# Row maxima of an attention stage: combined on VectorE, with the bias of the exponential as one GpSimd operation

## The chip, the cores and the metric

The kernel is one program on one core of a Trainium2 chip. The metric is the device time of one execution in microseconds (us). Before the change the median of three runs was 1572.13 us (1569.23 to 1573.56). The engines are called PE (TensorE matmuls, with its weight loads as PEld), DVE (VectorE), ACT (ScalarE), POOL (GpSimd) and SP (SyncE, which issues most transfers).

## What is computed

The reference is a stack of four residual layers over x (8 x 256 x 512): a WKV mixer, a ternary feed-forward layer, a cross attention, and a gated ternary feed-forward layer. The change lies in the cross attention. Cut to what matters:

```
q = fq_sym((x @ Wq + bq) / sqrt(32), per head row)      # integers times a step QS
k, v = fq_sym(...)                                      # 2048 keys, 16 heads of 32
attn = softmax(q @ k.T)
attn = fq_unsigned(attn)     # s = max(attn row) / 255;  round(attn / s) in 0..255
out  = attn @ v
```

The largest probability of a row becomes 255, so the kernel needs no division before rounding: with integer scores SS and the row's step QS it takes exp(QS * SS - QS * max(SS) + ln 255), writes it as uint8 (which rounds), and has the row's total from the same instruction. For that, ScalarE needs a bias column per head: NQ * max + ln 255, with NQ = -QS.

## The kernel before

There are 16 row tiles q of 128 query rows (`NT`), and 16 heads h. A pair (q, h) is a **unit**, u = 16 q + h, and there are 256. Each engine runs its own program over the units in the same order, and semaphores tie them together. Most of it is a rolled loop over q with the 16 heads written out.

For each unit:

- PE (`scores`, L1171 to L1180) multiplies QT by KT into the PSUM tile pS, in two halves of 1024 keys, two matmuls each. A half of pS is written again only when DVE has read the one of the unit before (`maxed`, L1175).
- DVE (L1245 to L1252) reads each half once: it copies it to SS in SBUF (1024 columns, fp32) and puts its row maximum into `top[:, h, half]`. Such an instruction is followed by a short one that writes the accumulator out. Before half 0 it waits for the exponential of four units before, because SS is a ring of 4 (`RING`, L1250).
- POOL (L1296 to L1300) combines the two maxima and multiplies by NQ in one instruction on a 128 x 1 column (L1297), waits for itself (`scaled`), and adds ln 255 in a second one (L1300), which sets `biased`.
- ACT (L1342) waits for `biased` and takes the exponential of 2048 columns into E as uint8, with the total of the row.
- SP (L1158) transposes E as pairs of bytes into EP by DMA, once `exped` is there and POOL has unpacked that slot's old content.
- POOL (L1308), three units late (`UNPACK_LAG`), unpacks EP to fp16 in ET: a cast of 128 x 2048. In POOL's program of a unit it stands behind the two column operations.
- PE (`weigh`, L1182), seven units late (`LAG`), multiplies ET by VI: 16 narrow matmuls in two groups of eight, one behind each half of the scores.

Once per row tile there is more. POOL copies the tile's 16 steps to NQ at h = 0 (L1294) and adds the bias of the projection to X (L1313). DVE divides eight heads by their totals twice, at h = 7 and h = 15 (L1260, L1264), and adds the projected result to X at h = 15 (L1274). PE transposes the result at h = 8 and 9 (L1220) and projects it at h = 11 to 14 (L1202, fp32). ACT scales the transposed result behind the exponential of h = 7 (L1352).

The function `behind(q, h, lag)` gives the unit that lies `lag` units before (q, h), or nothing where there is none. `hold` on POOL is a wait followed by a count on a semaphore of its own.

Of the kernel before, what the change touches and what calls it, by code (L numbers as in the profile page):

```python
# [21 lines left out]
ALU = mybir.AluOpType  # L22
# [20 lines left out]
def live(n):  # L43

    return not isinstance(n, int) or 0 <= n < NT


def later(n, k):

    return not isinstance(n, int) or n >= k  # L50
# [53 lines left out]
def row_tile(t, n):  # L104

    return t[:, bass.ds(n, 1), :].rearrange("p a d -> p (a d)")
# [965 lines left out]
LN255 = float(np.log(255.0))  # L1072
# [6 lines left out]
def attention(nc, g, Wp, bp, q_scratch, w_scratch):  # L1079
# [10 lines left out]
    with ExitStack() as ctx:  # L1090
# [9 lines left out]
        top = t.sb("top", [P, HEADS, 2])  # L1100
        nbias = t.sb("nbias", [P, HEADS, 2])
        total, inv = t.sb("total", [P, HEADS]), t.sb("inv", [P, HEADS])
        NQS, NQ = t.sb("NQS", [P, NT, HEADS]), t.sb("NQ", [P, HEADS])
# [10 lines left out]
        scored, maxed, scaled, biased, exped, unpacked, weighed = (  # L1114
            t.sem(k) for k in ("scored", "maxed", "scaled", "biased", "exped", "unpacked", "weighed"))
# [6 lines left out]
        def over_row_tiles(eng, body):  # L1122


            for h in range(HEADS):
                body(0, h)
            with eng.Fori(1, NT) as q:
                for h in range(HEADS):
                    body(q, h)
            for h in range(HEADS):  # L1130
                body(NT, h)

        def behind(q, h, lag):

            if h < lag:
                q, h = q - 1, h + HEADS
            return (q, h - lag) if live(q) else None

        unit = lambda q, h: q * HEADS + h

        @block.sync
        def _(sp):
            sp.dma_start(bpg[:], bp.rearrange("(a n) -> a n", a=1).broadcast_to([P, D])).then_inc(b_in, 16)

            def hold(semaphore, value):

                sp.wait_ge(semaphore, value)
                sp.sem_inc(waited, 1)

            sp.dma_start(wp[:], Wp).then_inc(w_in, 16)  # L1150

            def body(q, h):
                if live(q):
                    u = unit(q, h)
                    hold(exped, u + 1)
                    if later(q, 1) or h >= RING:
                        hold(unpacked, u - RING + 1)
                    sp.dma_start_transpose(EP[:, h % RING], E[:, h % RING].bitcast(U16)).then_inc(ep_in[h % RING], 16)  # L1158
            for h in range(HEADS):
                body(0, h)  # L1160
            with sp.Fori(1, NT) as q:
                for h in range(HEADS):
                    body(q, h)

            sp.wait_ge(scored, 2 * NT * HEADS)
            sp.dma_start(g.W1[:, 0:SLICES * HID1], w_scratch.rearrange("p k n -> p (k n)")).then_inc(next_in, 16)
            sp.wait_ge(next_in, 16)
# [59 lines left out]
        @block.vector  # L1227
        def _(dve):
            dve.wait_ge(b_in, 16)
            nc.vector.tensor_scalar(bpg[:], bpg[:], g.gate[:, 1:2], None, ALU.mult).then_inc(nqs, 1)  # L1230
            nc.vector.tensor_scalar(NQS[:], g.QS[:], -1.0, None, ALU.mult).then_inc(nqs, 1)

            def statistics(tiles):

                for m in tiles:
                    dve.wait_ge(gained, m + 1)
                    nc.vector.bn_stats(g.stats[:, m, :], g.X[:, m, :]).then_inc(stats, 1)

            def body(q, h):
                if isinstance(q, int) and q == NT and h in (LAG, LAG + 4 + DC):  # L1240
                    statistics(range(NT - 3) if h == LAG else range(NT - 3, NT - 1))
                    if h > LAG:
                        dve.wait_ge(stats, NT - 1)
                        ln_vector(dve)
                for half in range(2):  # L1245
                    if live(q):
                        u = unit(q, h)
                        dve.wait_ge(scored, 2 * u + half + 1)
                        if half == 0 and (later(q, 1) or h >= RING):
                            dve.wait_ge(exped, u - RING + 1)  # L1250
                        nc.vector.tensor_scalar(SS[:, h % RING, half * HALF:(half + 1) * HALF], pS[:, half, :], 1.0, None,  # L1251
                                                ALU.mult, ALU.max, accum_out=top[:, h, half:half + 1]).then_inc(maxed, 1)  # L1252

                for part, at in ((0, 7 + LAG + 1), (1, LAG)):
                    m = q if part == 0 else q - 1
                    if h == at and live(m):
                        r = 2 * m + part
                        lo = 8 * part
                        dve.wait_ge(weighed, unit(m, 8 * part + 7) + 1)
                        nc.vector.reciprocal(inv[:, lo:lo + 8], total[:, lo:lo + 8]).then_inc(inverted, 1)  # L1260
                        dve.wait_ge(inverted, r + 1)
                        if later(m, 1):
                            dve.wait_ge(o_turned, m)
                        nc.vector.tensor_tensor(  # L1264
                            ON[:, lo * HD:(lo + 8) * HD].rearrange("p (h d) -> p h d", h=8),
                            pO[:, part, 0:8 * HD].rearrange("p (h d) -> p h d", h=8),
                            inv[:, lo:lo + 8].rearrange("p (h o) -> p h o", o=1).broadcast_to([P, 8, HD]),
                            ALU.mult).then_inc(normed, 1)
                done = q - 1
                if h == LAG + 4 + DC and live(done):  # L1270
                    xt = row_tile(g.X, done)
                    dve.wait_ge(projected, done + 1)
                    dve.wait_ge(x_biased, done + 1)
                    nc.vector.scalar_tensor_tensor(out=xt, in0=pP[:], scalar=g.gate[:, 1:2], in1=xt, op0=ALU.mult,  # L1274
                                                   op1=ALU.add).then_inc(gained, 1)
            over_row_tiles(dve, body)
            statistics([NT - 1])
            dve.wait_ge(stats, NT)
            dve.wait_ge(ln_ready, 1)

        @block.gpsimd
        def _(pool):
            pool.wait_ge(nqs, 2)

            def hold(semaphore, value):

                pool.wait_ge(semaphore, value)
                pool.sem_inc(held, 1)

            def body(q, h):  # L1290
                if live(q):
                    u = unit(q, h)
                    if h == 0:
                        nc.gpsimd.tensor_copy(NQ[:], row_tile(NQS, q)).then_inc(unit_in, 1)  # L1294
                        hold(unit_in, q + 1)
                    hold(maxed, 2 * u + 2)  # L1296
                    nc.gpsimd.tensor_scalar(nbias[:, h, 0:1], top[:, h, 0:1], top[:, h, 1:2], NQ[:, h:h + 1], ALU.max,  # L1297
                                            ALU.mult).then_inc(scaled, 1)
                    hold(scaled, u + 1)
                    nc.gpsimd.tensor_scalar(nbias[:, h, 1:2], nbias[:, h, 0:1], LN255, None, ALU.add).then_inc(biased, 1)  # L1300
                late = behind(q, h, UNPACK_LAG)
                if late:
                    r = late[1] % RING
                    v = unit(*late)
                    hold(ep_in[r], (v - r) * 4 + 16)
                    if later(late[0], 1) or late[1] >= RING:
                        hold(weighed, v - RING + 1)
                    nc.gpsimd.tensor_copy(ET[:, r], EP[:, r].bitcast(U8).rearrange("p c (q b) -> p c b q", b=2)).then_inc(unpacked, 1)  # L1308
                if live(q):
                    if h == 0:  # L1310

                        xt = row_tile(g.X, q)
                        nc.gpsimd.tensor_tensor(xt, xt, bpg[:], ALU.add).then_inc(x_biased, 1)  # L1313
            over_row_tiles(pool, body)
            g.before.clear()

# [311 lines left out]
```

## Time and profile before

| | us |
|---|---|
| median of three runs | 1572.13 |
| the profiled execution | 1566.57 |
| its span in the profile | 1564.8 |
| PE, DVE, ACT, POOL busy | 1124.1, 1155.7, 956.9, 786.1 |

The span is the time from the first to the last instruction of the profiled execution; the execution's own time is 1.8 us more. Busy time counts the instructions on data, so an engine that is held by a semaphore is idle. The attention stage is the stretch from about 567 us to 1315 us, nearly half of the span. Other stages share nothing with the change but the chip. Times in a timeline are microseconds from the start of the span; durations of single instructions in listings are nanoseconds.

### The profile page before, as it was taken

How to read it: one execution, taken by the hardware profiler on the slowest of the kernel's cores; microseconds unless marked ns; L12 is line 12 of the kernel's file. 1: busy time of each engine (PE TensorE's matmuls, PEld its weight loads, DVE VectorE, ACT ScalarE, POOL GpSimd, SP SyncE). 2: the span in 40 equal slices, each digit the busy share in tenths (PEclk: the TensorE clock that was granted, in tenths of full speed). 3: DMA queues.
4: the chain of work that ended last, by engine and by line, in shares of the span. 5: the costliest groups of instructions: out<-in, count | busy, mean ns of one | idle time of the engine just before them, and what ended most of it. 6: DMA issues, size and time to landing. Idle time of an engine off the chain costs nothing. (4 is left out here: it accounts for less than half of the span.)

```text
span 1564.8 us, 26213 instructions
## 1 busy us (share of the span) xinstructions
PE 1124.1 (72%) x7536; PEld 532.7 (34%) x7536; DVE 1155.7 (74%) x1984; ACT 956.9 (61%) x1042; POOL 786.1 (50%) x919
## 2 busy tenths in 40 slices
PE   1222378959978946777777777777777775999997
PEld 0111133324434403333333333333333332444443
DVE  6999688936667858889898888889888886333332
ACT  4776276842223657787777778777777873443332
POOL 2444000002325038898988889888988993000000
PEclk9999999989988958888878888878888886999999
DMA  8100373455544965555555555555545545324332
GB/s 347 42 27 14 99 200 97 131 162 124 111 101 89 253 172 103 110 102 104 103 102 104 100 107 102 107 101 104 103 98 107 104 97 152 76 70 90 96 93 74
DMA packets 474694, 175.09 MB, mean 112 GB/s; under 512 B 444448, under 2 KB 464928, under 8 KB 473504
## 3 DMA queue, kind: packets, MB, share of 16 engines
q1 hardware_dynamic: 461984, 153.28, 44.0%
q10 hardware_dynamic: 10944, 12.72, 2.4%
q0 software_dynamic: 1728, 8.65, 1.8%
q8 instruction: 16, 0.26, 0.1%
q14 instruction: 22, 0.18, 0.0%
HBM read 47.59 MB, written 16.91 MB: 41 GB/s over the span
## 5 line engine op out<-in xcount | busy, mean ns | idle before, releaser
L1251 DVE TENSOR_SCALAR_CACHE_REDUCE at_SS<-at_pS 128x1024 f32<-128x1024 f32 x512 | 603.6, 1222 | 97.0 <-ACT at_E L1342 51.7
L1342 ACT ACTIVATE at_E<-at_SS,at_nbias,QS 128x2048 uint8<-128x2048 f32 x256 | 536.9, 2097 | 161.0 <-POOL at_nbias L1300 160.8
L1308 POOL CAST at_ET<-at_EP 128x2048 f16<-128x2048 uint8 x256 | 484.0, 1891 | 18.6 <-issue 2.0
L1178 PE MATMUL at_pS<-KT,at_QT 128*128 128x512 bf16 x1024 | 371.6, 451 | 124.0 <-DVE at_SS L1251 100.8
L1190 PEld LDWEIGHTS at_pO<-VI,at_ET 128*128 128x128 f16 x4096 | 177.2, 101 | 265.2 <-POOL at_ET L1308 134.3
L1190 PE MATMUL at_pO<-VI,at_ET 128*128 128x32 f16 x4096 | 189.5, 181 | 67.7 <-POOL at_ET L1308 66.5
L1447 PE MATMUL f_pG<-KT,f_XT 128*128 128x512 f16 (+1 forms) x768 | 156.6, 364 | 11.4 <-DMA f_XT<-f_XP 9.9
L1178 PEld LDWEIGHTS at_pS<-KT,at_QT 128*128 128x128 bf16 x1024 | 73.1, 104 | 209.8 <-DVE at_SS L1251 151.4
L802 PE MATMUL kv_pKV<-kv_wkv,kv_CT 128*128 128x512 f32 x256 | 113.3, 602 | 12.4 <-DMA kv_CT<-in_ctx_cols 12.3
L1447 PEld LDWEIGHTS f_pG<-KT,f_XT 128*128 128x128 f16 x768 | 75.4, 98 | 92.4 <-DMA f_XT<-f_XP 11.1
L1519 DVE TENSOR_TENSOR f_HF<-f_SG,f_pG 128x1408 f32<-128x1408 f32 x16 | 25.9, 1621 | 106.8 <-ACT f_SG L1482 106.8
L1297 POOL TENSOR_SCALAR at_nbias<-at_top,at_NQ 128x1 f32<-128x1 f32 x256 | 97.4, 381 | 12.0 <-DVE at_SS L1251 10.4
L1202 PE MATMUL at_pP<-at_wp,at_OT 128*128 128x512 f32 x128 | 85.0, 756 | 17.0 <-issue 17.0
L283 POOL TENSOR_TENSOR wkv_W<-wkv_W,wkv_C 128x512 f32<-128x512 f32 x32 | 52.5, 1662 | 72.5 <-ACT wkv_W L358 72.5
L570 PE MATMUL f_pH<-W,f_XT 128*128 128x512 f16 x256 | 65.7, 416 | 25.1 <-DMA f_XT<-f_XQ 22.9
L1300 POOL TENSOR_SCALAR at_nbias<-at_nbias 128x1 f32<-128x1 f32 x256 | 56.9, 222 | 49.9 <-POOL at_nbias L1297 49.9
L802 PEld LDWEIGHTS kv_pKV<-kv_wkv,kv_CT 128*128 128x128 f32 x256 | 48.5, 193 | 76.8 <-issue 61.5
L386 PE MATMUL wkv_pT<-ident,wkv_EK 128*128 128x128 f32 x64 | 15.7, 427 | 80.3 <-ACT wkv_EK L336 80.3
L1482 ACT ACTIVATE f_SG<-f_pG 128x1408 f32<-128x1408 f32 x16 | 21.5, 1344 | 74.3 <-PE f_pG L1447 74.3
L579 PE MATMUL f_pO<-W,f_HT 128*128 128x512 f16 x256 | 59.5, 387 | 10.1 <-DMA f_HT<-f_HQ 8.9
L957 PE MATMUL qr_pQ<-wq,qr_XT 128*128 128x512 f32 x128 | 59.8, 612 | 0.0
L842 POOL TENSOR_TENSOR kv_KR<-kv_KI,pieces 128x512 f32<-128x512 f32 x16 | 18.5, 1155 | 78.5 <-ACT pieces L818 78.5
(202 smaller groups left out, 1431.1 us busy)
## 6 DMA issues: line engine op xcount, KB each, us to landing
f_raw<-in_w POOLq DMA_DIRECT2D x12, 704.0 KB, 4.6
wkv_rawW<-in_w SPq DMA_DIRECT2D x2, 4096.0 KB, 18.7
q_scratch<-qr_QT SPq DMA_DIRECT2D x16, 512.0 KB, 3.1
at_QT<-q_scratch ACTq DMA_DIRECT2D x64, 128.0 KB, 2.9
w_scratch<-f_tern ACTq DMA_DIRECT2D x12, 352.0 KB, 2.3
KT<-w_scratch SPq DMA_DIRECT2D x1, 4224.0 KB, 12.8
X<-in_x SPq DMA_DIRECT2D x4, 1024.0 KB, 7.8
wkv_C<-in_ctx_cols SPq DMA_DIRECT2D x8, 512.0 KB, 4.1
```

Source lines behind the costliest of these rows:

```text
L570: ins = nc.tensor.matmul(pH[:, 512 * w:512 * w + 512], XT[:, i, c, :], W1[:, c, 512 * w:512 * w + 512], start=(c == 0), stop=(c == DC - 1))
L579: ins = nc.tensor.matmul(pO[:, i, :], HT[:, i, c, :], W2[:, c, :], start=(c == 0), stop=(c == HC - 1))
L802: ins = nc.tensor.matmul(pKV[:, i, half * D:half * D + D], CT[:, j, c, :], wkv[:, c, half * D:half * D + D], start=(c == 0), stop=(c == DC ...
L957: ins = nc.tensor.matmul(pQ[:, i, :], XT[:, i, c, :], v.wq[:, c, :], start=(c == 0), stop=(c == DC - 1))
L1178: ins = nc.tensor.matmul(pS[:, half, 512 * w:512 * w + 512], QT[:, h, :], g.KT[:, h, lo:lo + 512], start=True, stop=True)
L1190: ins = nc.tensor.matmul(o, ET[:, h % RING, k // 2, k % 2, :], g.VI[:, k, h * HD:(h + 1) * HD], start=(k == 0), stop=(k == NT - 1))
L1202: ins = nc.tensor.matmul(pP[:], OT[:, step, :], wp[:, step, :], start=(step == 0), stop=(step == DC - 1))
L1251: nc.vector.tensor_scalar(SS[:, h % RING, half * HALF:(half + 1) * HALF], pS[:, half, :], 1.0, None, ALU.mult, ALU.max, accum_out=top[:, h ...
L1297: nc.gpsimd.tensor_scalar(nbias[:, h, 0:1], top[:, h, 0:1], top[:, h, 1:2], NQ[:, h:h + 1], ALU.max, ALU.mult).then_inc(scaled, 1)
L1308: nc.gpsimd.tensor_copy(ET[:, r], EP[:, r].bitcast(U8).rearrange("p c (q b) -> p c b q", b=2)).then_inc(unpacked, 1)
L1342: nc.scalar.activation(E[:, h % RING].rearrange("p (c q b) -> p c b q", b=2, q=P), SS[:, h % RING, :].rearrange("p (c b q) -> p c b q", b= ...
L1447: ins = nc.tensor.matmul(pG[:, which, lo:lo + width], XT[:, i, k, :], w[:, k % DC, at:at + width], start=(k == 0), stop=(k == 2 * DC - 1))
```

## The change

The maximum of the two halves becomes a DVE instruction on a 128 x 1 column, whose two inputs are columns of `top` in SBUF and whose output is `nbias[:, h, 0:1]`. It is issued one unit late: the maximum of unit u - 1 stands in DVE's program between the two halves of unit u. POOL then makes the bias in one instruction, times NQ plus ln 255, for which it waits on DVE's `scaled`. At the start of a tile POOL waits for its own last bias operation before it overwrites NQ.

```diff
@@ DVE @@
             def body(q, h):
+                before = behind(q, h, 1)
...
                         nc.vector.tensor_scalar(SS[:, h % RING, half * HALF:(half + 1) * HALF], pS[:, half, :], 1.0, None,
                                                 ALU.mult, ALU.max, accum_out=top[:, h, half:half + 1]).then_inc(maxed, 1)
+                    if half == 0 and before:
+
+                        hb = before[1]
+                        dve.wait_ge(maxed, 2 * unit(*before) + 2)
+                        nc.vector.tensor_tensor(nbias[:, hb, 0:1], top[:, hb, 0:1], top[:, hb, 1:2], ALU.max).then_inc(scaled, 1)
@@ POOL @@
                     if h == 0:
+                        if later(q, 1):
+                            hold(biased, u)
                         nc.gpsimd.tensor_copy(NQ[:], row_tile(NQS, q)).then_inc(unit_in, 1)
                         hold(unit_in, q + 1)
-                    hold(maxed, 2 * u + 2)
-                    nc.gpsimd.tensor_scalar(nbias[:, h, 0:1], top[:, h, 0:1], top[:, h, 1:2], NQ[:, h:h + 1], ALU.max,
-                                            ALU.mult).then_inc(scaled, 1)
                     hold(scaled, u + 1)
-                    nc.gpsimd.tensor_scalar(nbias[:, h, 1:2], nbias[:, h, 0:1], LN255, None, ALU.add).then_inc(biased, 1)
+                    nc.gpsimd.tensor_scalar(nbias[:, h, 1:2], nbias[:, h, 0:1], NQ[:, h:h + 1], LN255, ALU.mult,
+                                            ALU.add).then_inc(biased, 1)
```

## Rows read from the trace of the kernel before

**Rows 1.** One window of the attention stage: busy us per engine (instructions), PEclk, DMA share, GB/s

```profile
900.00:1000.00 100.00, 73.60 (x729) 35.93 (x730) 86.80 (x154) 78.67 (x79) 89.90 (x111) 0.86 0.53 104
```

**Rows 2.** Waits of 600 to 1250 us: engine, line, releaser, us, times, longest

```profile
ACT at_E L1342 <- POOL at_nbias L1300: 139.7, 214, 1.7
...
DVE at_SS L1251 <- ACT at_E L1342: 48.3, 91, 1.6
...
DVE at_SS L1251 <- PE at_pS L1178: 38.1, 25, 2.7
```

**Rows 3.** Timeline of POOL, one unit: start us, us, engine, line, operation

```profile
905.74 0.38 POOL L1297 TENSOR_SCALAR at_nbias<-at_top,at_NQ 128x1 f32<-128x1 f32 x1
906.32 0.22 POOL L1300 TENSOR_SCALAR at_nbias<-at_nbias 128x1 f32<-128x1 f32 x1 [0.20 <-POOL at_nbias L1297]
906.61 1.89 POOL L1308 CAST at_ET<-at_EP 128x2048 f16<-128x2048 uint8 x1
908.48 0.38 POOL L1297 TENSOR_SCALAR at_nbias<-at_top,at_NQ 128x1 f32<-128x1 f32 x1
```

**Rows 4.** Instructions of one line, the copy at each tile's start; then one in time

```profile
L1294 POOL COPY at_NQ<-at_NQS x16: 197/198/198, 567.0 to 1253.1; 128x16 f32 x15, 128x16 f32<-128x16 f32 x1
...
933.08 0.20 POOL L1294 COPY at_NQ<-at_NQS 128x16 f32 x1
933.66 0.38 POOL L1297 TENSOR_SCALAR at_nbias<-at_top,at_NQ 128x1 f32<-128x1 f32 x1 [0.38 <-POOL at_NQ L1294]
```

**Rows 5.** Timeline of DVE, end of a row tile

```profile
926.22 1.22 DVE L1251 TENSOR_SCALAR_CACHE_REDUCE at_SS<-at_pS 128x1024 f32<-128x1024 f32 x1
927.36 0.08 DVE L1251 DVE_READ_ACCUMULATOR at_SS<-at_pS 128x1 f32 x1
927.36 0.20 DVE L1260 RECIPROCAL at_inv<-at_total 128x8 f32<-128x8 f32 x1
927.59 0.42 DVE L1264 TENSOR_TENSOR at_ON<-at_pO,at_inv 128x256 f32<-128x256 f32 x1
927.94 0.74 DVE L1274 SCALAR_TENSOR_TENSOR X<-at_pP,gate,X 128x512 f32 x1
928.59 1.21 DVE L1251 TENSOR_SCALAR_CACHE_REDUCE at_SS<-at_pS 128x1024 f32<-128x1024 f32 x1
```

**Rows 6.** Timeline of the last layer's start: two narrow DVE operations in a row

```profile
1323.70 0.15 DVE L175 TENSOR_TENSOR f_ln_tmp<-stats 128x1 f32<-128x1 f32 x1
1323.88 0.15 DVE L176 TENSOR_SCALAR f_ln_tmp<-f_ln_tmp 128x1 f32<-128x1 f32 x1
```

**Rows 7.** Timeline of attention's start, POOL just released by DVE

```profile
574.57 0.08 DVE L1251 DVE_READ_ACCUMULATOR at_SS<-at_pS 128x1 f32 x1
...
574.86 0.38 POOL L1297 TENSOR_SCALAR at_nbias<-at_top,at_NQ 128x1 f32<-128x1 f32 x1 [1.57 <-DVE at_SS L1251]
```

**Rows 8.** One line of the first layer (ns min/median/max); then both engines in time

```profile
L461 DVE TENSOR_TENSOR wkv_ND<-wkv_ND,wkv_R x16: 673/1666/1753, 43.2 to 165.4; 128x512 f32<-128x512 f32 x16
...
97.48 3.03 POOL L283 TENSOR_TENSOR wkv_W<-wkv_W,wkv_C 128x512 f32<-128x512 f32 x2 [6.81 <-ACT wkv_W L358]
98.07 1.41 DVE L454 SCALAR_TENSOR_TENSOR X<-wkv_pY,gate,X 128x512 f32 x2
99.39 1.66 DVE L461 TENSOR_TENSOR wkv_ND<-wkv_ND,wkv_R 128x512 f32<-128x512 f32 x1
```

**Rows 9.** A narrow DVE operation of the query stage, ns min/median/max

```profile
L1052 DVE TENSOR_SCALAR qr_qs<-qr_qs x16: 174/175/1037, 479.1 to 548.5; 128x16 f32<-128x16 f32 x16
```

**Rows 10.** Timeline of PE, first projection of a tile, then one at full clock

```profile
912.71 2.04 PE L1202 MATMUL at_pP<-at_wp,at_OT 128*128 128x512 f32 x2 [1.06 <-issue]
...
919.90 1.10 PE L1202 MATMUL at_pP<-at_wp,at_OT 128*128 128x512 f32 x2
...
922.35 1.10 PE L1202 MATMUL at_pP<-at_wp,at_OT 128*128 128x512 f32 x2
```

**Rows 11.** Timeline of POOL, the addition to X

```profile
936.47 1.27 POOL L1313 TENSOR_TENSOR X<-X,at_bpg 128x512 f32 x1
```

## The prediction

> **What bounds the kernel now.** First the windows of busy time: in a stretch of 100 us of the attention stage POOL is busy for 89.90, DVE for 86.80, ACT for 78.67 and PE for 73.60, at a granted TensorE clock of 0.86 [rows 1]. So two engines are candidates. The list of waits separates them: ACT waits for POOL's bias column in 214 units, 139.7 us together, and DVE waits 48.3 us for ACT, which means that DVE had run ahead until its ring of four was full [rows 2]. POOL's timeline shows the bound itself. It repeats from 905.74 to 908.48, that is 2.74 us per unit, with no idle time but the 0.20 that it waits for its own first column operation [rows 3]. The copy that opens a row tile confirms it over the whole stage: 16 copies from 567.0 to 1253.1, so 45.74 us per tile [rows 4], against 16 x 2.74 = 43.8 for the units, the rest being the copy and the addition to X [rows 4, 11]. POOL sets the stage's length.
>
> POOL's unit splits into 0.58 from the first column operation to the second, 0.29 from there to the cast, and 1.87 from the cast to the next unit [rows 3].
>
> **What the change removes.** The first column operation on POOL (0.38) and the wait of 0.20 behind it go. The second one stays, with a column for its factor. Its price isn't in the trace: 0.22 with one constant, 0.38 with two columns [rows 3]. I take 0.30, the middle, since it has one of each, and keep 0.22 and 0.38. With 0.07 to the cast (0.29 less 0.22), POOL's own work per unit becomes 0.30 + 0.07 + 1.87 = 2.24.
>
> **What it adds on DVE.** One instruction on a 128 x 1 column per unit. DVE's halves follow each other 1.14 to 1.15 apart (926.22 to 927.36) [rows 5], so 2.29 per unit. A narrow operation takes 0.15 [rows 6], and the next wide one starts some 0.08 before the end of a preceding one (927.94 + 0.74 against 928.59) [rows 5]. That gives 0.07; between 0.05 and 0.18, the spacing of two that wait for each other [rows 6], I take 0.10. Its wait on `maxed` costs nothing: the value is that of the unit before, whose last accumulator was written before half 0 began. So DVE alone would need 2.39 per unit. It also has 1.23 per tile at h = 15 (927.36 to 928.59) and 0.58 at h = 7, the same pair without the addition to X [rows 5]: 1.81.
>
> If the two engines only exchanged semaphores, the ring would hide the rest, and DVE would be the bound: 16 x 2.39 + 1.81 = 40.1 per tile, plus what PE makes it wait. That is the rival called *free* below. I don't forecast it, for the following reason.
>
> **Where the two engines meet.** The new DVE instruction reads two tensors in SBUF, and POOL's cast reads SBUF for 1.89 of every unit. In the first layer, a DVE operation with two inputs in SBUF (L461) takes 0.67 at best and 1.67 in the median [rows 8]. One of them starts at 99.39 while POOL's pair of operations runs until 97.48 + 3.03 = 100.51, and ends at 101.05. So it did its 0.53 us of streaming after POOL had ended. The pair ahead of it (L454) has one input in PSUM, runs in the same stretch, and takes 0.70 each [rows 8]. Width is no protection: a 128 x 16 operation takes 0.17 in the median and 1.04 once, while POOL was busy [rows 9]. No row shows a cast as the other party, so the price lies between nothing and the full remainder of a cast. I take the full remainder, as the rows with a POOL operation on SBUF inputs show it.
>
> The Trainium skill, "SBUF — State Buffer", section "Who interferes with whom", says that a DVE instruction with two SBUF inputs contends with a GpSimd instruction that reads SBUF, and that whoever issues first has the shared ports for its whole instruction. By that rule the cast counts like any other; without it the sum would be that of *free*. For L461 the trace agrees, with 1.67 against 0.67 [rows 8].
>
> **The chain that follows.** The maximum of u - 1 releases POOL's bias operation, the cast follows it in POOL's program, and DVE is ready for the next maximum 2.3 to 2.4 later, while that cast still runs. The maximum then waits for the end of the cast. This is a closed loop of both engines with no ring in it:
>
> - cast's end to the maximum's end: 0.02 (the stream starts at once, as at 100.51)
> - to POOL's start: 0.21, as 574.65 to 574.86 [rows 7]
> - bias operation and gap: 0.37
> - cast: 1.89 [rows 3]
>
> Sum 2.49 per unit, above DVE's own 2.39, so DVE idles for some 0.1 within it. In a tile that is 39.8. On top of it, because nothing buffers any longer:
>
> - the copy to NQ, with its wait, takes 0.58 until the next operation [rows 4], of which 0.23 runs beside the maximum: 0.35
> - the addition to X takes 1.27, less 0.03 of overlap and the same 0.21 [rows 11]: 1.03
> - DVE's 1.81, less the idle 0.1 in each of two places: 1.6
> - PE: DVE waited 38.1 us for it in 14.2 tiles [rows 2], 2.7 per tile. Of this 1.06 is PE waiting for ACT's scaled transposes before the first projection [rows 10]. That wait ends, since ACT no longer lags four units. I take 1.3 for the rest, with 0.5 and 3 as ends.
>
> Together 44.1 per tile against 45.74: 1.65 less. Over 16 tiles that is 26 us. At the stage's start the first bias comes 1.2 later, as it waits for half 0 of the next unit; the first tile lacks about 2.6 of the additions from PE and from the narrow DVE work of a tile before. So 28 us in all. The tail behind the last bias (three casts, normalisation, projection) is unchanged, and the last layer has none of this.
>
> The profiled execution took 1566.57 and would take 1538.6. Its time lies 5.6 us under the median of the runs shown; the same 28 off the median gives **1544**.
>
> What is moved past what: DVE's new instruction stands ahead of half 1, so half 1, its release of PE and the next scores all stand behind a POOL cast. The exponential starts about 1.3 us later after its maxima than before, but the ring gives it 3 units of 2.49, and it needs 1.2 + 0.4 + 2.2, so ACT, SP's transposes and the casts behind them keep their slack. SP's and ACT's queues have no new entry.
>
> **The rivals.**
>
> *Free* (0.22): a 128 x 1 operation slips in beside the cast. For it: no row shows that a cast holds anything, and the operation is tiny. Against it: rows 8 and 9. Then 40.1 + 1.3 = 41.4 per tile, 4.3 less, 65 us with the start: 1507.
>
> *PE stalls stay* (0.13): everything as forecast, but PE's clock falls as often in the projections as now. A pair of projection matmuls takes 2.04 at the low level of 1.2 GHz and 1.10 at 2.4 GHz [rows 10], and DVE, which can now catch up nothing, pays the 2.7 to 3 per tile in full. That is 1.4 to 1.7 x 15, so 21 to 26 us back: about 1568, level with before.
>
> *Slow loop* (0.08), which ends slower: the loop maximum, bias, cast at its upper prices. The maximum needs its full 0.15 after the cast, the bias operation 0.38, so 0.15 + 0.21 + 0.45 + 1.89 = 2.70 per unit, 43.2 per tile, and with the same additions of 4.3 it is 47.5: 28 us more, 1600. It decides from 2.59 per unit on, where the tile is back at 45.7. Against it speaks only how directly L461 streams once POOL ends.
>
> *The change does less than it says* (0.02): POOL is held by something else that fills the freed 0.58, such as the transposes landing late; no change.
>
> **How the numbers follow.** The forecast's own case has 0.55. With the bias operation's ends (0.08 x 256 = 20 us either way) its own range is 1522 to 1567. The whole range takes in most of *free* and all of *PE stalls stay*: 1502 to 1577, which leaves out a part of *free* and *slow loop*. A measurement of this kernel can tell 0.3%, 4.7 us, from no change. Faster: 0.51 of the forecast, 0.22, 0.06 of *PE stalls stay*: 0.79. Same: 0.04 + 0.05 + 0.02, so 0.11. Slower: 0.08 + 0.02 = 0.10.
>
> **What the profile would show.** If the forecast is right: the tile copies stand 44 us apart; the new DVE operation lasts some 0.2 to 0.3 instead of 0.15 in most units, much more in the unit of the addition to X, and ends with a cast; POOL idles about 0.2 before each bias operation, put down to DVE; DVE's waits for ACT are gone. *Free* would show the new operation at 0.15 throughout, copies 41 to 42 apart, and gaps on POOL. *PE stalls stay* would show DVE waiting for PE for 40 us or more. I am wrong in the main if POOL's unit isn't near 2.5, or if the new operation is long although no cast runs.

## The result, and the profile after

| | before | after |
|---|---|---|
| median of four runs, us | 1571.32 (1569.23 to 1573.56) | 1516.51 (1511.09 to 1519.97) |
| ratio, 95% interval | | 0.9648 (0.9616 to 0.968) |
| profiled execution, us | 1566.57 | 1519.97 |
| span, us | 1564.8 | 1518.2 |
| row tile of attention, us | 45.74 | 42.23 |

The change makes the kernel 54.8 us faster, 3.5%. The direction was forecast, the size was not: 28 us were forecast. The stage accounts for the whole gain, as 16 x (45.74 - 42.23) = 56 us. The two profiled executions differ by less, 46.6 us. In the second one the stages ahead of attention ended 5.4 us later (its first tile copy starts at 572.4, not 567.0), and the stretch from the last layer's first narrow DVE operation to the end took 244.8 us, not 241.1. The change touches neither.

The same window of busy time as in [rows 1], with the same columns:

```profile
900.00:1000.00 100.00, 72.33 (x774) 40.97 (x790) 99.78 (x204) 83.38 (x85) 84.78 (x83) 0.88 0.56 113
```

DVE went from 86.80 to 99.78, POOL from 89.90 to 84.78. Read alone, this says that DVE is now the bound. It isn't quite so, since an instruction that is held by the other engine counts as busy here, as the spread of the single line suggests (duration in ns, min/median/max) and the timelines below show:

```profile
L1258 DVE TENSOR_TENSOR at_nbias<-at_top x256: 149/223/1339, 576.4 to 1244.2; 128x1 f32<-128x1 f32 x128
...
L1302 POOL COPY at_NQ<-at_NQS x16: 196/196/197, 572.4 to 1205.9; 128x16 f32 x15, 128x16 f32<-128x16 f32 x1
```

The new operation on one column takes 0.149 at best, 0.223 in the median and 1.339 at worst. The 16 tile copies are (1205.9 - 572.4) / 15 = 42.23 apart.

The timeline of POOL over two units, the start of a row tile and the addition to X:

```profile
903.27 0.27 POOL L1305 TENSOR_SCALAR at_nbias<-at_nbias,at_NQ 128x1 f32<-128x1 f32 x1 [0.22 <-DVE at_nbias L1258]
903.59 1.89 POOL L1314 CAST at_ET<-at_EP 128x2048 f16<-128x2048 uint8 x1
905.70 0.26 POOL L1305 TENSOR_SCALAR at_nbias<-at_nbias,at_NQ 128x1 f32<-128x1 f32 x1 [0.22 <-DVE at_nbias L1258]
906.02 1.89 POOL L1314 CAST at_ET<-at_EP 128x2048 f16<-128x2048 uint8 x1
909.29 0.27 POOL L1305 TENSOR_SCALAR at_nbias<-at_nbias,at_NQ 128x1 f32<-128x1 f32 x1 [1.38 <-DVE at_nbias L1258]
909.61 1.89 POOL L1314 CAST at_ET<-at_EP 128x2048 f16<-128x2048 uint8 x1
911.45 0.20 POOL L1302 COPY at_NQ<-at_NQS 128x16 f32 x1
912.00 0.27 POOL L1305 TENSOR_SCALAR at_nbias<-at_nbias,at_NQ 128x1 f32<-128x1 f32 x1 [0.36 <-POOL at_NQ L1302]
912.37 1.89 POOL L1314 CAST at_ET<-at_EP 128x2048 f16<-128x2048 uint8 x1
914.22 1.27 POOL L1319 TENSOR_TENSOR X<-X,at_bpg 128x512 f32 x1
915.59 0.26 POOL L1305 TENSOR_SCALAR at_nbias<-at_nbias,at_NQ 128x1 f32<-128x1 f32 x1
```

and that of DVE in the same stretch:

```profile
905.27 0.22 DVE L1258 TENSOR_TENSOR at_nbias<-at_top 128x1 f32<-128x1 f32 x1
905.42 1.21 DVE L1252 TENSOR_SCALAR_CACHE_REDUCE at_SS<-at_pS 128x1024 f32<-128x1024 f32 x1
...
908.92 0.15 DVE L1258 TENSOR_TENSOR at_nbias<-at_top 128x1 f32<-128x1 f32 x1
909.00 1.22 DVE L1252 TENSOR_SCALAR_CACHE_REDUCE at_SS<-at_pS 128x1024 f32<-128x1024 f32 x1
...
916.48 1.33 DVE L1258 TENSOR_TENSOR at_nbias<-at_top 128x1 f32<-128x1 f32 x1
917.74 1.21 DVE L1252 TENSOR_SCALAR_CACHE_REDUCE at_SS<-at_pS 128x1024 f32<-128x1024 f32 x1
```

The plain unit, one without work of the row tile, is 2.43 (903.27 to 905.70). The cast of 903.59 ends at 905.48, the maximum of 905.27 ends with it at 905.49, and POOL starts its bias operation 0.21 later. The maximum of 908.92 comes when no cast runs (the one of 906.02 ended at 907.91) and takes 0.15. The maximum of 916.48 meets the cast that the addition to X has delayed, 915.91 to 917.80, and takes 1.33: it ends with that cast.

The waits of 600 to 1200 us in the changed kernel, for the same pairs as in [rows 2]:

```profile
ACT at_E L1348 <- POOL at_nbias L1305: 89.4, 190, 1.4
...
DVE at_SS L1252 <- PE at_pS L1178: 0.8, 4, 0.2
```

DVE's waits for PE have gone almost wholly, and those for ACT don't appear any more. PE still waits, but for DVE; before the first projection of a tile, where it waited 1.06 before, it doesn't wait now.

### The profile page after: what moved, and what is told of

Read it like the earlier page. It is cut to its first block and busy times, and to the rows that moved or that the text cites. A ratio compares the mean times of both kernels' runs of the same rounds, so it can differ in the third digit from the quotient of the medians.

```text
span 1518.2 us, 25653 instructions
## 1 busy us (share of the span) xinstructions
PE 1076.9 (71%) x7427; PEld 547.9 (36%) x7536; DVE 1196.0 (79%) x2240; ACT 954.8 (63%) x1042; POOL 702.6 (46%) x663
## 5 line engine op out<-in xcount | busy, mean ns | idle before, releaser
L1178 PE MATMUL at_pS<-KT,at_QT 128*128 128x512 bf16 x915 | 336.0, 444 | 183.3 <-DVE at_SS L1252 155.5
L1190 PEld LDWEIGHTS at_pO<-VI,at_ET 128*128 128x128 f16 x4096 | 189.4, 101 | 162.7 <-issue 54.1
L1178 PEld LDWEIGHTS at_pS<-KT,at_QT 128*128 128x128 bf16 x1024 | 69.6, 103 | 246.0 <-DVE at_SS L1252 203.5
L1305 POOL TENSOR_SCALAR at_nbias<-at_nbias,at_NQ 128x1 f32<-128x1 f32 x256 | 67.7, 265 | 90.5 <-DVE at_nbias L1258 83.6
L1258 DVE TENSOR_TENSOR at_nbias<-at_top 128x1 f32<-128x1 f32 x256 | 75.1, 293 | 0.0
L1202 PE MATMUL at_pP<-at_wp,at_OT 128*128 128x512 f32 x128 | 72.7, 656 | 1.3 <-issue 1.3
L611 ACT ACTIVATE f_H<-f_pH,f_small 128x2048 f32<-128x2048 f32 x16 | 31.5, 1967 | 43.8 <-PE f_pH L570 43.8
```

The source lines that it names most:

```text
L1178: ins = nc.tensor.matmul(pS[:, half, 512 * w:512 * w + 512], QT[:, h, :], g.KT[:, h, lo:lo + 512], start=True, stop=True)
L1190: ins = nc.tensor.matmul(o, ET[:, h % RING, k // 2, k % 2, :], g.VI[:, k, h * HD:(h + 1) * HD], start=(k == 0), stop=(k == NT - 1))
L1202: ins = nc.tensor.matmul(pP[:], OT[:, step, :], wp[:, step, :], start=(step == 0), stop=(step == DC - 1))
L1258: nc.vector.tensor_tensor(nbias[:, hb, 0:1], top[:, hb, 0:1], top[:, hb, 1:2], ALU.max).then_inc(scaled, 1)
```

## The experiments

Experiment 8 starts from the kernel before, all others from the changed one. All were timed against the kernel before; experiments 1 to 4 ran on one chip, 5, 6, 7 and 10 on a second and 8 and 9 on a third. Experiments 4 and 5 leave out part of the computation, as their texts say. In some of the diffs leading blanks are cut, and the lines that declare a semaphore or a scratch column are left out.

**1. The changed kernel again**

> The changed kernel itself, on the same chip as the three others, to compare them with: 1516 us, ratio to before 0.965, row tiles 42.2 us apart.

Measured: 1512.21 us, ratio 0.961 (0.9566 to 0.9653), tiles 42.25 apart.

**2. One of the two maxima in PSUM**

```diff
-pP = t.ps("pP", [P, D])
+pP = pT[:].rearrange("p c q -> p (c q)")
+top_p = t.ps("top_p", [P, HEADS])
...
-ALU.mult, ALU.max, accum_out=top[:, h, half:half + 1]).then_inc(maxed, 1)
+ALU.mult, ALU.max,
+accum_out=top[:, h, 0:1] if half == 0 else top_p[:, h:h + 1]).then_inc(maxed, 1)
...
-nc.vector.tensor_tensor(nbias[:, hb, 0:1], top[:, hb, 0:1], top[:, hb, 1:2], ALU.max).then_inc(scaled, 1)
+nc.vector.tensor_tensor(nbias[:, hb, 0:1], top_p[:, hb:hb + 1], top[:, hb, 0:1], ALU.max).then_inc(scaled, 1)
```

> The maximum of half 1 is put into PSUM, so DVE's new narrow operation has one input in SBUF and one in PSUM (the transposes and the projection share one PSUM bank to make room). Theory 'loop': DVE's narrow operation and POOL's cast exclude each other through SBUF, and that closes a loop of 2.43 us per unit. Then without two SBUF inputs the narrow operation lasts 0.15 in every unit, no unit with 1.3 is left, DVE's unit is 2.37 and the row tile 16 x 2.37 + 1.81 + 0.2 = 39.9 instead of 42.2: 37 us less than the changed kernel, about 1479 us, ratio to before 0.94. Rival 'DVE is full anyway' (DVE shows 99.5% busy): no change, 1516 us, ratio 0.965, narrow operation 0.22 as now.

Measured: 1485.98 us, ratio 0.944 (0.940 to 0.948), against 0.961 for the changed kernel on the same chip. The new operation and the tile copies of this kernel:

```profile
L1260 DVE TENSOR_TENSOR at_nbias<-at_top_p,at_top x256: 148/153/157, 569.7 to 1208.5; 128x1 f32<-128x1 f32 x128
...
L1304 POOL COPY at_NQ<-at_NQS x16: 196/196/198, 565.7 to 1172.1; 128x16 f32 x15, 128x16 f32<-128x16 f32 x1
```

All 256 take 0.15 now, and the tiles are 40.43 apart. DVE's timeline shows where the operation stands now, and POOL's row shows a cast that runs across it:

```profile
909.77 1.26 DVE L1253 TENSOR_SCALAR_CACHE_REDUCE at_SS<-at_pS 128x1024 f32<-128x1024 f32 x1
910.96 0.08 DVE L1253 DVE_READ_ACCUMULATOR at_SS<-at_pS 128x1 f32 x1
910.96 0.15 DVE L1260 TENSOR_TENSOR at_nbias<-at_top_p,at_top 128x1 f32<-128x1 f32 x1
911.03 1.22 DVE L1253 TENSOR_SCALAR_CACHE_REDUCE at_SS<-at_pS 128x1024 f32<-128x1024 f32 x1
912.17 0.14 DVE L1253 DVE_READ_ACCUMULATOR at_SS<-at_pS 128x1 f32 x1
```

```profile
909.65 1.89 POOL L1316 CAST at_ET<-at_EP 128x2048 f16<-128x2048 uint8 x1
```

The maximum of 910.96 runs inside the cast of 909.65 to 911.54 and isn't held. So the closed loop is shown: opening it is worth 26 us (1512.21 to 1485.98). What held the operation was having both inputs in SBUF.

DVE's unit is 2.40 (909.77 to 912.17), 0.03 over my 2.37: the accumulator's write to PSUM takes 0.14 instead of 0.08, and the wide instruction behind it 1.26 instead of 1.22. That is a part of why the tile is 40.43 and not the expected 39.9, and the gain 26 us and not 37. DVE is busy throughout with nothing held, so it is the bound now.

**3. The second column as the scalar of a tensor_scalar**

```diff
-nc.vector.tensor_tensor(nbias[:, hb, 0:1], top[:, hb, 0:1], top[:, hb, 1:2], ALU.max).then_inc(scaled, 1)
+nc.vector.tensor_scalar(nbias[:, hb, 0:1], top[:, hb, 0:1], top[:, hb, 1:2], None,
+ALU.max).then_inc(scaled, 1)
```

> The same maximum of two SBUF columns, but as a tensor_scalar with the second column as its per-partition scalar, so with one SBUF tensor input and one scalar. If only a second tensor input makes it wait for the cast, it behaves like psum_top: 39.9 us per row tile, about 1479 us. If a tensor_scalar on SBUF waits as the narrow ones of the query stage did (0.17 in the median, 1.04 once), it stays at 42.2 per tile, about 1516 us, with 0.22 for the narrow operation and 1.3 once per tile.

Measured: 1489.04 us, ratio 0.9454 (0.9415 to 0.9493), tiles 40.79 apart.

```profile
L1258 DVE TENSOR_SCALAR at_nbias<-at_top x256: 206/209/216, 572.4 to 1217.0; 128x1 f32<-128x1 f32 x128
...
903.22 0.21 DVE L1258 TENSOR_SCALAR at_nbias<-at_top 128x1 f32<-128x1 f32 x1
...
902.88 1.89 POOL L1315 CAST at_ET<-at_EP 128x2048 f16<-128x2048 uint8 x1
```

No instance waits, although both columns lie in SBUF: the one of 903.22 runs inside a cast. The form takes 0.21 instead of 0.15, but never more. A column as a scalar doesn't act as a second tensor input here. The versions of experiments 2 and 3 can't be told apart by their ratios, and they beat the changed kernel by 1.7 and 1.5% (1485.98 and 1489.04 against 1512.21); this one is an edit of one instruction.

**4. Without the addition of the projection's bias to X**

```diff
-nc.gpsimd.tensor_tensor(xt, xt, bpg[:], ALU.add).then_inc(x_biased, 1)
+pool.sem_inc(x_biased, 1)
```

> Leaves out the addition of the projection's bias to X on POOL (1.27 us, once per row tile). Theory 'loop': it stands in the closed loop and costs 1.16 per tile there, so 18.6 us less than the changed kernel, about 1498 us, and the one narrow operation of 1.3 per tile becomes 0.22. Rival 'DVE is full anyway': POOL's work is hidden, no change, 1516 us.

Measured: 1500.1 us, ratio 0.9518 (0.9483 to 0.9553), so 12 us under the changed kernel; tiles 41.22 apart, 1.01 less. The longest maximum is 0.56 instead of 1.34. The addition stands in the loop, at 1.0 per tile rather than 1.16. The 12 us are less than the 18.6 expected and than the 16 that the tiles give.

**5. The edits of experiments 2 and 4 together**

> The maximum of half 1 in PSUM, and the addition of the projection's bias to X on POOL left out. Theory 'loop': with the loop opened by PSUM, POOL's 1.27 per tile is hidden behind DVE, so no gain over the kernel with the PSUM column alone (39.9 per tile). If it gains another 18 us, POOL is still in a closed loop there.

Measured: 1485.04 us, ratio 0.9433 (0.9405 to 0.9462), tiles 40.31 apart against 40.43. With the loop open, POOL's 1.27 per tile is worth 0.12. The same edit gives 12 us with the loop and about nothing without (ratios 0.944 and 0.9433, taken on two chips). That is the clearest sign of the loop.

**6. POOL's two operations kept**

```diff
-nc.gpsimd.tensor_scalar(nbias[:, h, 1:2], nbias[:, h, 0:1], NQ[:, h:h + 1], LN255, ALU.mult,
-ALU.add).then_inc(biased, 1)
+nc.gpsimd.tensor_scalar(nbias[:, h, 1:2], nbias[:, h, 0:1], NQ[:, h:h + 1], None, ALU.mult).then_inc(multiplied, 1)
+hold(multiplied, u + 1)
+nc.gpsimd.tensor_scalar(nbias[:, h, 1:2], nbias[:, h, 1:2], LN255, None, ALU.add).then_inc(biased, 1)
```

> Only the first half of the change: the maximum on DVE one unit late, but POOL still makes the bias in two operations (times NQ, wait for itself, plus ln 255). Theory 'loop': the second operation lengthens the closed loop by its 0.2 of waiting and 0.22 to 0.29, less what the first saves, so about 0.45 per unit: 2.43 + 0.45 = 2.88 per unit, 16 x 2.88 + 3.3 = 49.4 per tile, 115 us more than the changed kernel: about 1630 us, slower than before. Rival without a loop (POOL's own work 2.2 + 0.45 = 2.65 per unit, 44.2 per tile): about 1548 us.

Measured: 1616.88 us, ratio 1.0286 (1.0245 to 1.0326): slower than before. POOL's timeline:

```profile
900.14 1.89 POOL L1316 CAST at_ET<-at_EP 128x2048 f16<-128x2048 uint8 x1
902.25 0.29 POOL L1306 TENSOR_SCALAR at_nbias<-at_nbias,at_NQ 128x1 f32<-128x1 f32 x1 [0.22 <-DVE at_nbias L1259]
902.74 0.21 POOL L1308 TENSOR_SCALAR at_nbias<-at_nbias 128x1 f32<-128x1 f32 x1 [0.20 <-POOL at_nbias L1306]
903.01 1.89 POOL L1316 CAST at_ET<-at_EP 128x2048 f16<-128x2048 uint8 x1
```

The unit is 2.87 (900.14 to 903.01), as the loop theory had it (2.88). The tile is 48.37, 1.0 less than expected: its work beyond the units comes to 2.5 and not 3.3. Moving the maximum to DVE without merging POOL's two operations costs 3%, so the gain needs both parts of the change.

**7. ScalarE's scaling of the transposed result one head later**

```diff
-                if h == LAG and live(q - 1):
+                if h == LAG + 1 and live(q - 1):
```

> The changed kernel with ScalarE's scaling of the transposed result one head later (behind the exponential of h = 8 instead of h = 7), so that PE has to wait for it again before the first projection, as it did before the change. Theory: the waits of DVE for PE disappeared because PE no longer idled there and so no projection ran at the low clock. Then PE idles some 0.5 to 1 us before h = 11's projection, some projections show 1.1 us per matmul instead of 0.63, and DVE waits for PE 10 to 40 us in all: 1526 to 1556 us. Rival, that the waits went because of the new pace of the unit alone: no matmul of L1202 above 0.68, DVE's waits for PE under 5 us, 1516 us.

Measured: 1538.17 us, ratio 0.976 (0.9725 to 0.9795), 22 us over the changed kernel; tiles 43.75 apart, 1.52 more. The waits of 600 to 1200 us:

```profile
DVE at_SS L1252 <- PE at_pS L1178: 20.7, 18, 2.1
...
PE at_pP L1202 <- issue: 11.7, 13, 0.9
```

PE's wait ahead of the first projection is back, 0.9 in 13 tiles, and DVE waits 20.7 instead of 0.8. The projection's matmuls in the same stretch, first in the changed kernel, then here:

```profile
L1202 PE MATMUL at_pP<-at_wp,at_OT x112: 592/634/676, 641.0 to 1196.1; 128*128 128x512 f32 x112
```

```profile
L1202 PE MATMUL at_pP<-at_wp,at_OT x104: 592/676/1192, 640.3 to 1173.2; 128*128 128x512 f32 x104
```

In the changed kernel none of them is slow; here the first pair of a tile takes 1.7 to 2.1 instead of 1.10 in 8 of 13 tiles. The two parts of the cost can be read apart in single tiles. Where the pair is fast DVE waits 0.74, where it takes 2.04 DVE waits 2.11:

```profile
858.76 1.10 PE L1202 MATMUL at_pP<-at_wp,at_OT 128*128 128x512 f32 x2 [0.90 <-issue]
...
860.33 1.23 DVE L1252 TENSOR_SCALAR_CACHE_REDUCE at_SS<-at_pS 128x1024 f32<-128x1024 f32 x1 [0.74 <-PE at_pS L1178]
...
901.56 2.04 PE L1202 MATMUL at_pP<-at_wp,at_OT 128*128 128x512 f32 x2 [0.90 <-issue]
...
904.49 1.23 DVE L1252 TENSOR_SCALAR_CACHE_REDUCE at_SS<-at_pS 128x1024 f32<-128x1024 f32 x1 [2.11 <-PE at_pS L1178]
```

**8. The same wait taken away from the kernel before**

```diff
-                if h == LAG and live(q - 1):
+                if h == LAG - 1 and live(q - 1):
```

> The kernel before, with ScalarE's scaling of the transposed result one head earlier (behind the exponential of h = 6), so PE's wait of 1.06 us before the first projection goes. Theory: that wait is what lowers the clock in the projections and makes DVE wait for PE. Then DVE waits for PE 0 to 15 us in the stretch of 600 to 1200 us where it waited about 35 us, no matmul of the projection takes over 0.7 there, and the time does not change (within 5 us of before), since POOL sets the pace. Rival, that the waits belong to the projections themselves at POOL's pace: they stay at 30 us or more, with matmuls of 1.2 us.

Measured: 1571.53 us, ratio 1.0015 (0.9999 to 1.0031), no change. What DVE's wide instruction waited for:

```profile
its engine sat idle before it (us, times) until:
  ACT at_E L1342: 59.4, 90
  PE at_pS L1178: 2.7, 7
```

The listing of DVE's L1251, from 600 to 1200 us, has 2.7 us of idle time until PE, where the kernel before had 35.4 in this stretch. Its idle time until ACT rose from 43.7 to 59.4, so DVE is still held to POOL's pace, and the total doesn't change.

A part of my expectation missed: some projection matmuls still take 1.17. They are one pair, in one tile of 13, and DVE does wait for it:

```profile
915.52 2.03 PE L1202 MATMUL at_pP<-at_wp,at_OT 128*128 128x512 f32 x2
...
918.43 1.23 DVE L1251 TENSOR_SCALAR_CACHE_REDUCE at_SS<-at_pS 128x1024 f32<-128x1024 f32 x1 [1.11 <-PE at_pS L1178]
```

The kernel before had a first pair slower than 1.10 in 9 of 13 tiles. There PE's wait alone costs DVE 1.34, and with a slow pair behind it 2.71 (the granted clock is 1.00 in 729 to 734 us and 0.50 in 684 to 689 us):

```profile
729.84 1.10 PE L1202 MATMUL at_pP<-at_wp,at_OT 128*128 128x512 f32 x2 [1.06 <-issue]
...
731.40 1.23 DVE L1251 TENSOR_SCALAR_CACHE_REDUCE at_SS<-at_pS 128x1024 f32<-128x1024 f32 x1 [1.34 <-PE at_pS L1178]
...
684.12 2.05 PE L1202 MATMUL at_pP<-at_wp,at_OT 128*128 128x512 f32 x2 [1.06 <-issue]
...
687.05 1.23 DVE L1251 TENSOR_SCALAR_CACHE_REDUCE at_SS<-at_pS 128x1024 f32<-128x1024 f32 x1 [2.71 <-PE at_pS L1178]
```

So the wait and the slow pair cost something each, and nearly all slow pairs go with the wait. The clock doesn't stop falling, it falls elsewhere: its mean over 600 to 1200 us is 0.85 before, 0.84 here and 0.87 in the changed kernel.

**9. The maximum behind its own unit's half 1**

```diff
-                    if half == 0 and before:
-                        hb = before[1]
-                        dve.wait_ge(maxed, 2 * unit(*before) + 2)
+                    if half == 1 and live(q):
+                        hb = h
+                        dve.wait_ge(maxed, 2 * unit(q, h) + 2)
```

> The changed kernel, but the maximum stands right behind half 1 of its own unit instead of between the halves of the next one, so DVE waits for its own last accumulator before it. Theory 'loop': the closed loop of maximum, bias and cast has the same members and stays at 2.43 per unit, and DVE's self-wait of some 0.1 uses up the 0.06 it has to spare: 0 to 0.06 per unit more, 0 to 15 us over the changed kernel. If being one unit late is what makes the version fast, it costs more than 20 us.

Measured: 1555.87 us, ratio 0.9887 (0.9847 to 0.9926), some 40 us over the changed kernel; tiles 44.43 apart. The 0 to 15 us of the loop theory missed, and the other number, over 20 us, held.

```profile
901.95 0.08 DVE L1252 DVE_READ_ACCUMULATOR at_SS<-at_pS 128x1 f32 x1
902.06 0.16 DVE L1257 TENSOR_TENSOR at_nbias<-at_top 128x1 f32<-128x1 f32 x1
902.27 1.22 DVE L1252 TENSOR_SCALAR_CACHE_REDUCE at_SS<-at_pS 128x1024 f32<-128x1024 f32 x1
...
900.13 1.89 POOL L1313 CAST at_ET<-at_EP 128x2048 f16<-128x2048 uint8 x1
```

DVE waits 0.11 for its own accumulator, and the next half starts only 0.21 after the maximum instead of 0.08 to 0.15. The unit is 2.62 (902.06 to 904.68), set by DVE: the cast has ended 0.04 before the maximum starts (902.02), so none is met. What was missed is thus DVE's own unit, which grew past the loop's 2.43. Why the half behind the maximum starts so late is open. Being one unit late is worth most of the change's gain.

**10. One more narrow DVE operation**

```diff
                         nc.vector.tensor_tensor(nbias[:, hb, 0:1], top[:, hb, 0:1], top[:, hb, 1:2], ALU.max).then_inc(scaled, 1)
+                        nc.vector.memset(spare[:], 0.0)
```

> The changed kernel with one more narrow DVE operation per unit behind the maximum (a memset of a 128 x 1 scratch column, which nothing reads; it adds 0.07 to 0.1 on DVE). Theory 'loop': DVE has 0.06 per unit to spare in the loop of 2.43, so it costs 0 to 0.04 per unit, 0 to 10 us. Rival 'DVE is full anyway': the whole 0.07 to 0.1 per unit, 18 to 26 us.

Measured: 1516.27 us, ratio 0.9632 (0.9603 to 0.9661); tiles 42.28 apart against 42.23. It fits the loop theory, but proves little: the memset takes 0.06 and the next half starts as early as without it, so it may cost DVE nothing. So neither the loop theory nor the rival is tested by it.

## Why the prediction was wrong in size

The points in its own order:

- **POOL set the pace before**: right. Experiment 8 removed DVE's waits for PE, and the time stayed.
- **The bias operation**: taken at 0.30 between 0.22 and 0.38; measured 0.265.
- **The maximum and the cast exclude each other**: right, and shown by experiments 2 and 3. The signs that were named came too: 0.22 in the median, the longest where the addition to X delays a cast, the ends with a cast's end (905.49 and 917.81), POOL idle for 0.2 before its bias operation, and no waits of DVE for ACT. The rows on the query stage were stronger than stated: the 128 x 16 operation took over 1.0 in two of 16 instances, not once (1.03 at 486.48 and 1.04 at 494.66), both while POOL worked.
- **The rival *free*** did not happen in the changed kernel. Its number (1507) and its copies 41 to 42 apart are nearer to the result than the forecast's 1544 and 44, but by luck: its picture, 0.15 throughout, is wrong. By its own 4.3 per tile it would also be about 1503, since 16 x 4.3 is 69 us and not 65.
- **The loop per unit**: forecast 2.49, measured 2.43. The members are 1.89, 0.01 to the maximum's end, 0.20 or 0.21 to POOL, and 0.33 for the bias operation and its gap (0.37 forecast). Over 256 units that is 15 us, and the bias operation gives 9 of them. This is the second step that was off.
- **The additions per tile**: copy 0.28 (912.00 - 909.29 - 2.43; 0.35 forecast), addition to X 1.16 (1.03), DVE's two narrow groups 1.16 and 0.50 (1.6 together). These are read from the timeline; left out, the addition to X gave only 1.01 (experiment 4). Near enough.
- **What PE makes DVE wait**: this is the step that failed most. Of 2.7 per tile I let the 1.06 go, which was right, and kept 1.3 "for the rest". Measured 0.8 us in 14 tiles, 0.06 per tile. I had treated the rest as the projections' own cost. In single tiles the wait alone costs DVE 1.34, and what is left of the 2.7 is slow matmuls behind that wait, which went with it: experiment 8 takes away only that wait and 35.4 us become 2.7, experiment 7 puts it back and 0.8 becomes 20.7. About 1.25 x 16 = 20 us.

The forecast's tile is 44.1. With the measured terms in place of the forecast ones (16 x 2.43, and 0.28, 1.16, 1.66 and 0.06) the same sum gives 42.0, and the tile measured is 42.2. So the form of the sum holds, and two of its terms, off by 15 and 20 us, more than cover the miss of 27. The time lies under the forecast's own range (1522 to 1567) and in the whole one only because that was widened for *free*.

The rival *PE stalls stay* took the same step further and was wrong by more. *Slow loop* did not happen either: it has 2.70 per unit. Experiment 6 shows that its turning point was placed well, since a loop of 2.87 does end slower than before.

The Trainium skill's rule ("SBUF — State Buffer", "Who interferes with whom") that two SBUF inputs contend with a GpSimd instruction that reads SBUF agrees with the runs in both directions: 0.22 and up to 1.34 with two, 0.15 with one. By the same section of the Trainium skill a tensor_scalar, too, can contend when it runs in one of the modes that use both ports. The one of experiment 3 did not (206 to 216 ns in 256 instances), while one of the query stage took over 1.0 twice [rows 9].

## What to carry to other kernels

A semaphore loop between two engines may have no buffer in it even though a ring lies beside it: look for a shared resource that closes it, and test by opening it at one place and by taking work out with the loop open and closed. A small DVE operation on two SBUF tensors beside a busy POOL is better written with one input in PSUM or with a column as its scalar. When a wait at the head of a group goes, slow work behind it may go too; look at single tiles with and without it before a remainder is carried over.

## What was unexpected of the hardware

- A DVE instruction that is held shows as busy: DVE at 99.78 of 100 us with 1.8 of every tile's 42.2 us still to be had (tiles of 40.4 with the loop open).
- Writing the accumulator to PSUM takes 0.14 against 0.08 to SBUF, and the wide instruction behind it 1.26 against 1.22.
- A tensor_scalar with a column as scalar, 128 x 1 in SBUF, takes 0.21 and never waited for a cast; the tensor_tensor takes 0.15 and did.
- The granted clock falls as deep after the change as before (0.50 in 852 to 854 us before and in 866 to 868 us after), but no longer in the projections, and DVE then waits for PE 0.8 us instead of 35.4.
